# A transformer block on one core: normalised rows of three feed-forward chunks turned by VectorE instead of TensorE

## What was changed

Chunk 0 is still turned by TensorE. In chunks 1 to 3 the 16 transposes per chunk of TensorE (T) leave the ring; VectorE turns the rows in 16 instructions of 32 x 512 elements, SBUF to SBUF, behind the tiles 7, 8 and 9 of the chunk before, and ScalarE and VectorE then split them ahead of tile 10. The turned rows, and the attention output that shares their place, have two homes that alternate by chunk. The output projection moves from behind tile 7 to behind tile 5. The SiLU waits for the gate product alone, no longer for gate and up. At the start of chunk 0 two of the four high parts are made by VectorE, and the first gate product waits for the low parts one by one. Loads and small tiles move to go with this.

```diff
...
         R4 = cursor[0]
+        RX = R4 + 4 * (DT * ROWSTEP - FH % LINE)
+        RS = RX + 4 * CT * D
+        RY = R1 + -(-(RS - R1) // (4 * LINE)) * 4 * LINE
+        cursor[0] += 4 * LINE
         v_all = at("v_all", [P, BATCH * KV_HEADS * KT * HD], F32)
         RQ = cursor[0]
 
...
+        assert cursor[0] <= RS
+        region(RS)
+        sums = at("sums", [P, 8 * 2 * CHUNK // P], F32)
...
+        assert cursor[0] <= RY
+        region(RY)
+        qaug += [at(f"qaug{i}", [P, SEQ], F32R) for i in range(2, 4)]
         kaug += [at("kaug1", [P, SEQ], F32R)]
...
-        region(R4)
-        den = at("den", [P, DT, CHUNK], F32)
-        o_in = at("o_in", [P, DT, CHUNK], F32)
-        region(R4)
-        oh = at("oh", [P, DT, CHUNK], F32R)
-        ol = at("ol", [P, DT, CHUNK], F32R)
+        den, o_in, oh, ol, z2t, z2h, z2l = [], [], [], [], [], [], []
+        for i, start in enumerate((R4, RY)):
+            region(start)
+            den += [at(f"den{i}", [P, DT, CHUNK], F32)]
+            o_in += [at(f"o_in{i}", [P, DT, CHUNK], F32)]
+            region(start)
+            oh += [at(f"oh{i}", [P, DT, CHUNK], F32R)]
+            ol += [at(f"ol{i}", [P, DT, CHUNK], F32R)]
+            region(start)
+            z2t += [at(f"z2t{i}", [P, DT, ROWSTEP], F32)[:, :, CHUNK:2 * CHUNK]]
+            region(start)
+            z2 = at(f"z2_{i}", [P, DT, ROWSTEP], F32R)
+            z2h += [z2[:, :, 0:CHUNK]]
+            z2l += [z2[:, :, CHUNK:2 * CHUNK]]
+        AR = R1 + -(-(cursor[0] - R1) // (4 * LINE)) * 4 * LINE
+        region(RX)
         xz = at("xz", [P, CT, D], F32)
-        z2h = at("z2h", [P, DT, CHUNK + ROWGAP], F32R)[:, :, 0:CHUNK]
-        z2l = at("z2l", [P, DT, CHUNK + ROWGAP], F32R)[:, :, 0:CHUNK]
-        AR = cursor[0]
+        assert cursor[0] == RS
+        region(AR)
         act = [at(f"act{i}", [P, CHUNK], F32) for i in range(2)]
         region(AR)
         hl = [at(f"hl{i}", [P, CHUNK], F32R) for i in range(2)]
...
-        USES = [("G", h, h % 2) for h in range(8)] + [("O", 0, 0), ("O", 1, 1)] \
-            + [("G", 8, 0), ("G", 9, 1), ("G", 10, 0), ("T", 0, 1), ("T", 1, 0)]
+        USES = [("G", h, h % 2) for h in range(6)] + [("O", 0, 0), ("O", 1, 1)] \
+            + [("G", h, h % 2) for h in range(6, HT)]
         LAST_USES = [u for u in USES if u[0] == "G"]
         PER = len(USES)
-        AHEAD = 4
+        AHEAD = 2
+        O_LAST = USES.index(("O", 1, 1))
+        TURNED = {7: range(0, 4), 8: range(4, 10), 9: range(10, SQUARES * SQUARES)}
 
         def use_index(c, k):
             return AHEAD + PER * c + k
...
-                if c == 1:
-                    sp.wait_ge(s_full, 2)
                 if c > 1:
-                    sp.wait_ge(s_full, use_index(c - 2, 9) + 1)
+                    sp.wait_ge(s_full, use_index(c - 1, 0))
                 for kk in range(DT):
...
-                if c:
-                    sp.wait_ge(s_full, use_index(c - 1, 0))
+                if c == 1:
+                    sp.wait_ge(s_first2, 2)
+                if c > 1:
+                    sp.wait_ge(s_zt2, SQUARES * SQUARES * (c - 1))
...
             for c in range(CHUNKS):
                 load_x2(c)
+                if c == 0:
+                    load_xz(1)
+                    inverted_stored(TURNS - 1)
+                    load_o(1)
                 if c + 1 < CHUNKS:
-                    load_xz(c + 1)
-                    if c == 0:
-                        inverted_stored(TURNS - 1)
-                    load_o(c + 1)
                     store_x2(c + 1)
+                if c + 2 < CHUNKS:
+                    load_xz(c + 2)
+                    load_o(c + 2)
...
-            def turned(c, part, k, i):
-
-                a.wait_ge(s_full, k + 1)
-                for q in range(2):
-                    a.activation(z2h[:, 2 * part + q, :], slot(i, q), ACT.Copy).then_inc(s_zh2, 1)
+            def high_turned(c):
+
+                a.wait_ge(s_zt2, SQUARES * SQUARES * c)
+                for d in range(DT):
+                    a.activation(z2h[c % 2][:, d, :], z2t[c % 2][:, d, :], ACT.Copy).then_inc(s_zh2, 1)
 
             for r in range(2, TURN):
                 if r == TURN - 1:
-                    turned(0, 0, 2, -2)
+                    a.wait_ge(s_first2, 1)
+                    for d in range(2):
+                        a.activation(z2h[0][:, d, :], bank[d], ACT.Copy).then_inc(s_zh2, 1)
                 step(TURNS - 1, r)
 
 
...
             def gate(c, h, k, i):
                 n = HT * c + h
                 rows = rows_of(h)
-                a.wait_ge(s_full, k + 1)
+                a.wait_ge(s_gate, n + 1)
                 hidden_read(a, c, h)
                 a.activation(act[h % 2][0:rows, :], slot(i, 0)[0:rows, :], ACT.Silu).then_inc(s_silu, 1)
                 a.wait_ge(s_free, k + 1)
                 a.activation(hh[h % 2][0:rows, :], act[h % 2][0:rows, :], ACT.Copy).then_inc(s_hh, 1)
 
-            turned(0, 1, 3, -1)
             keep_o(TURNS - 1, 3)
...
                 for what, n, i in (LAST_USES if last else USES):
                     at_k = use_index(c, k)
                     if what == "G":
+                        if not last and n == HT - 1:
+                            high_turned(c + 1)
                         gate(c, n, at_k, i)
                         if not last and 1 <= n <= DT:
                             high_o(c + 1, n - 1)
-                    if what == "T":
-                        turned(c + 1, n, at_k, i)
                     k += 1
...
-            def low_turned(c, part, i):
-                for q in range(2):
-                    v.wait_ge(s_zh2, DT * c + 2 * part + q + 1)
-                    low = v.tensor_tensor(z2l[:, 2 * part + q, :], slot(i, q), z2h[:, 2 * part + q, :], ALU.subtract)
-                    if q:
-                        low.then_inc(s_free, 1)
+            xz_squares = xz[:, :, :].rearrange("p j (d n) -> p j d n", n=P)
+
+            def turn_squares(c, some):
+
+                turned = z2t[c % 2].rearrange("p d (j n) -> p j d n", n=P)
+                for k in some:
+                    rows, cols = (slice(SQUARE * q, SQUARE * (q + 1)) for q in divmod(k, SQUARES))
+                    if k == 0:
+                        v.wait_ge(s_z2, CT * (c + 1))
+                        v.wait_ge(s_full, use_index(c - 1, O_LAST) + 1)
+                    v.transpose(turned[cols, :, :, rows], xz_squares[rows, :, :, cols]).then_inc(s_zt2, 1)
+
+            def low_turned(c):
+                for d in range(DT):
+                    v.wait_ge(s_zh2, DT * c + d + 1)
+                    v.tensor_tensor(z2l[c % 2][:, d, :], z2t[c % 2][:, d, :], z2h[c % 2][:, d, :], ALU.subtract)                        .then_inc(s_zl2, 1)
...
             def hidden(c, h, k, i, means):
                 n = HT * c + h
@@ -1060,6 +1095,7 @@
                 if means:
                     v.wait_ge(s_st2, CT * (c + 2))
                 v.wait_ge(s_silu, n + 1)
+                v.wait_ge(s_full, k + 1)
                 v.tensor_tensor(act[h % 2][0:rows, :], slot(i, 1)[0:rows, :], act[h % 2][0:rows, :],
                                 ALU.mult).then_inc(s_free, 1)
...
-            v.wait_ge(s_score, 4 * STEPS)
-            v.wait_ge(s_pv, STEPS - 1)
-            for d in (0, 2, 3, 1):
-                if d == 1:
-                    v.wait_ge(s_pv, STEPS)
-                v.wait_ge(s_zh2, d + 1)
-                low = v.tensor_tensor(z2l[:, d, :], bank[d], z2h[:, d, :], ALU.subtract)
-                if d in (3, 1):
-                    low.then_inc(s_free, 1)
+            for part in range(2):
+                v.wait_ge(s_first2, part + 1)
+                for d in (2 * part, 2 * part + 1):
+                    if part == 1:
+                        v.tensor_copy(z2h[0][:, d, :], bank[d]).then_inc(s_zh2, 1)
+                    v.wait_ge(s_zh2, d + 1)
+                    v.tensor_tensor(z2l[0][:, d, :], bank[d], z2h[0][:, d, :], ALU.subtract).then_inc(s_zl2, 1)
             invert(TURNS - 1)
...
                 for what, n, i in (LAST_USES if last else USES):
                     at_k = use_index(c, k)
                     if what == "G":
-                        hidden(c, n, at_k, i, not last and n == 8)
-                        if not last and n == 9:
+                        if not last and n == HT - 1:
+                            low_turned(c + 1)
+                        hidden(c, n, at_k, i, not last and n == 7)
+                        if not last and n == 7:
                             norm2(c + 1)
+                        if not last and n in TURNED:
+                            turn_squares(c + 1, TURNED[n])
                     if what == "O":
                         add_x(c + 1, n, at_k, i)
-                    if what == "T":
-                        low_turned(c + 1, n, i)
                     k += 1
...
             def free_wait(c, k):
 
                 pe.wait_ge(s_free, use_index(c, 0) if k == 0 else use_index(c, k) - 1)
```

(103 more changed lines are left out.)

## The computation

```python
x = x + attention(layernorm(x), w_q, w_k, w_v, w_o)   # 32 heads of 16, 8 key/value heads, softmax
z = layernorm(x)
gate = z @ gate_w.T + (z @ gate_a.T) @ gate_b.T       # hidden width 1376, rank 16
up = z @ up_w.T + (z @ up_a.T) @ up_b.T
hidden = silu(gate) * up
x = x + hidden @ down_w.T + (hidden @ down_a.T) @ down_b.T
```

## Baseline

| what | value |
|---|---|
| median of 3 runs | 1174.84 us (1174.66 to 1174.9) |
| the profiled execution's own time | 1177.71 us |
| its span in the trace | 1175.9 us |
| TensorE (PE) busy over the span | 1149.0 us, 98% |
| TensorE weight loads (PEld) busy | 645.0 us, 55% |
| VectorE (DVE) busy | 791.8 us, 67% |
| ScalarE (ACT) busy | 687.1 us, 58% |
| GpSimd (POOL) busy | 195.5 us, 17% |
| share of TensorE in the chain that ended last | 93% |

### One profiled run, no edit

How to read it: one execution, slowest core, us unless ns; L and a number is a source line. 1 busy time by engine, 2 the same in 40 slices (tenths; PEclk the granted TensorE clock), 3 DMA queues, 4 the chain that set the end, 5 groups by cost and what they waited for, 6 DMA issues and landing times.

```text
span 1175.9 us, 20412 instructions
## 1 busy us (share of the span) xinstructions
PE 1149.0 (98%) x8331; PEld 645.0 (55%) x8331; DVE 791.8 (67%) x854; ACT 687.1 (58%) x1263; POOL 195.5 (17%) x228
## 2 busy tenths in 40 slices
PE   6999999999999999999999999999999999999998
PEld 5775333333333333333333333478888888888886
DVE  6667999999999999999999998321231133123112
ACT  3346888888888888888888887631112102111111
POOL 4261121211212121212121212011003001200000
PEclk9999999999999999999999999999999999999999
DMA  7743121122212121212121113240023005001000
GB/s 237 231 155 118 33 70 56 53 62 58 68 44 71 47 79 35 79 47 62 52 70 58 50 50 92 82 154 1 37 72 108 1 36 179 1 36 61 11 1 36
DMA packets 47197, 82.08 MB, mean 70 GB/s; under 512 B 14208, under 2 KB 15232, under 8 KB 46464
## 3 DMA queue, kind: packets, MB, share of 16 engines
q1 hardware_dynamic: 47104, 80.79, 21.9%
HBM read 52.71 MB, written 27.53 MB: 68 GB/s over the span
## 4 chain that ended last, share of the span: by engine, by line
PE 93%; DMA 2%; DVE 2%; ACT 1%; issue 1%; SPq 0%; ACTq 0%
PE psum L1249 27%; PE psum L1279 24%; PE psum L1123 13%; PE psum L1125 13%; PE psum L1124 13%; PE psum L1153 1%; DMA den<-inverted_sums 1%; DMA q_parts<-qp 1%; PE psum L1178 1%; DMA w_raw<-w_q 1%; PE psum L1349 1%; PE psum L1267 1%; DVE stats L897 0%; ACT w_sum L759 0%; PE psum L1135 0%
## 5 line engine op out<-in xcount | busy, mean ns | idle before, releaser
L938 DVE TENSOR_REDUCE negmax<-psum 128x1 f32<-128x1024 f32 x512 | 622.5, 1221 | 17.1 <-PE psum L1153 15.1
L823 ACT ACTIVATE probs<-psum 128x512 f32<-128x512 f32 x1024 | 556.2, 596 | 84.0 <-PE psum L1249 24.5
L1249 PE MATMUL psum<-qaug,kaug 50*128 50x512 f32 x1024 | 369.7, 446 | 0.3 <-ACT probs L823 0.3
L1153 PE MATMUL psum<-kaug,qaug 48*128 48x512 f32 x1024 | 366.8, 444 | 0.1
L1279 PE MATMUL psum<-probs,v_cur 128*32 128x256 f32 x3984 | 318.2, 391 | 7.3 <-issue 7.3
L1249 PEld LDWEIGHTS psum<-qaug,kaug 50*128 50x128 f32 x1024 | 149.8, 184 | 215.3 <-ACT probs L823 196.0
L868 ACT ACTIVATE act<-psum 128x512 f32<-128x512 f32 (+1 forms) x44 | 26.3, 598 | 281.3 <-PE psum L1125 281.3
L1063 DVE TENSOR_TENSOR act<-psum,act 128x512 f32<-128x512 f32 (+1 forms) x44 | 30.4, 691 | 237.5 <-ACT act L868 237.5
L1279 PEld LDWEIGHTS psum<-probs,v_cur 128*32 128x32 f32 x3984 | 79.2, 107 | 187.3 <-ACT probs L823 95.7
L1153 PEld LDWEIGHTS psum<-kaug,qaug 48*128 48x128 f32 x1024 | 149.0, 184 | 5.5 <-issue 3.7
L1123 PE MATMUL psum<-z2h,w_hi 128*128 128x512 f32 (+1 forms) x352 | 138.4, 393 | 1.4 <-DVE z2l L1089 1.4
(11 more groups left out here) (97 smaller groups left out, 833.7 us busy)
## 6 DMA issues: line engine op xcount, KB each, us to landing
qaug<-q_parts SPq DMA_DIRECT2D x192, 64.0 KB, 2.2
stage<-w_ffn SPq DMA_DIRECT2D x32, 260.0 KB, 2.7
q_parts<-qp SPq DMA_DIRECT2D x16, 512.0 KB, 3.1
o_sums<-o_raw SPq DMA_DIRECT2D x32, 256.0 KB, 2.1
kaug<-k_parts SPq DMA_DIRECT2D x96, 64.0 KB, 2.2
xin<-x SPq DMA_DIRECT2D x16, 256.0 KB, 3.8
qaug<-mrows SPq DMA_DIRECT2D x256, 2.0 KB
o_in<-o_sums SPq DMA_DIRECT2D x16, 256.0 KB
```

Source lines behind the costliest of these rows:

```text
L823: a.activation(probs[(r % 2) * 4 + s][:, :], bank[score_bank(r, n)], ACT.Exp, scale=SCALE)\
L938: v.tensor_reduce(negmax[pair % 2][:, col:col + 1], maxslot[q], AX_X, ALU.max, negate=True).then_inc(s_mred, 1)
L1153: ins = pe.matmul(maxslot[q][:, half * 512:(half + 1) * 512], qaug[pair % 4][rows, qt * P:(qt + 1) * P], kaug[pair // 2 % 2][rows, half * ...
L1249: pe.matmul(bank[score_bank(r, n)], kaug[pair // 2 % 2][rows, kt * P:(kt + 1) * P], qaug[pair % 4][rows, half * CHUNK:(half + 1) * CHUNK], ...
```

## On the chip

Change in run time: -0.56%.

| what | before | after |
|---|---|---|
| median of 15 runs each | 1176.46 us | 1172.03 us |
| lowest | 1174.15 us | 1169.65 us |
| the profiled execution's own time | 1177.71 us | 1169.65 us |
| its span in the trace | 1175.9 us | 1167.9 us |
| PE busy | 1149.0 us | 1142.7 us |

The ratio after to before is 0.9944, with a 95% interval of 0.992 to 0.9969, so between 3.6 and 9.4 us faster. Read on 1176.46 us the ratio itself is 6.6 us, while the medians differ by 4.4 and the lowest times by 4.5. The kernel before had executions of 1181.37, 1182.87, 1184.25 and 1189.59 us among its 15, the changed kernel one of 1189.81, a slow run that the ratio leaves out. 1172.03 us is 3.8 us above the predicted 1168.2 and near the upper end of its range.

A forecast was written before the change was run, and what follows sets the result against it. TensorE was taken to set the feed-forward time; 5.2 us for six blocks, 1.4 for chunk 0's start and 0.2 for the SiLU give 1174.8 - 6.8 = 1168.0. Predicted 1168.2 us, 8 in 10 between 1165.5 and 1172.5.

The forecast's parts named there:

- TensorE sets the time in the feed-forward part: Feed-forward part: TensorE busy 30.00 of 30.00 us, so whatever leaves its stream shortens the kernel if other engines deliver in time.
- A block costs 0.87 us, six 5.2: TensorE's stream in the feed-forward part: each block of eight transposes costs about 0.87 us, so removing six saves 5.2 us.
- The start of chunk 0 gains 1.4 us: Start of chunk 0: TensorE's 1.44 us idling for low parts goes, with the split shared by two engines.
- The earlier SiLU gains 0.2 us, once: Last tile: the earlier SiLU trims about 0.2 us off the wait.
- A turn takes 0.62 to 0.7 us: VectorE's added work: each of 16 turns takes 0.62 to 0.7 us, the last six 3.7 us.
- No wait, or a few tenths per chunk: Tile 10: hidden rows ready about when the covering 2.8 us of down product end, so TensorE waits at most tenths.
- Turns of twice the estimate, about 1179 us: Last six turns: at about 1.25 us each they end 3.7 us later, TensorE waits in three chunks; slower given 0.07.

## Review

### Why the kernel became some 4 us faster and not 6.8

**The main cause.** The changed kernel is faster because TensorE, which limits the whole feed-forward part, no longer does six blocks of eight transposes, and because it no longer idles for the low parts at the start of chunk 0. It is less fast than forecast because 3.2 of the 5.1 us that the blocks had cost came back as waiting: once in each of chunks 0 to 2 VectorE delivered the hidden rows of tile 10 late, since it was still at the turns and low parts of the next chunk. With the turns on VectorE and their deal behind tiles 7, 8 and 9 moved from 4, 6 and 6 to 6, 7 and 3, the feed-forward part took 391.22 us, in the changed kernel 394.41, and before 396.34. With all else of the change kept and TensorE turning the rows again it took 396.47.

**TensorE sets the time in the feed-forward part: right.** It stayed busy for 30.00 of 30.00 us within a chunk, and what left its stream there shortened the part by as much.

**A block costs 0.87 us, six 5.2: right.** With the turns dealt 6, 7 and 3, which removed the wait as well, the part is 396.34 - 391.22 = 5.12 us shorter, 0.85 us per block.

**The start of chunk 0 gains 1.4 us: right.** The stretch from chunk 0's transposes to its first gate matmul went from 5.18 to 3.67 us, by 1.51. With the old order of that work put back alone, it was 5.01 us.

**The earlier SiLU gains 0.2 us, once: right.** From the last tile 9 down product to the end took 9.26 us before, 9.0 after, and 8.98 with the early SiLU as the only change. In the rest of the feed-forward part it gains nothing (396.33 us with it alone, 396.34 before): there TensorE did not wait for the hidden rows in either.

**A turn takes 0.62 to 0.7 us: slightly too low.** It took 0.703 us, and six in a row 4.39, 0.73 each instead of the 3.7 us in all that were reckoned with. This did not show at the end: the six began at 855.05, 5.9 us ahead of the end of tile 10's products, and not the 5.4 us that were read from the kernel before. That the two errors made up for each other was luck.

The Trainium skill, "Vector Engine (DVE) Microarchitecture Reference", section "The reshape front-end and per-opcode configuration", says that the transpose sustains one element per cycle per lane. The trace agrees in kind: the same engine's passes over 512 float32 elements took 0.69 us beside 0.70 for a turn. "VectorE: DVE Perf Modes", section "The three transpose paths", of the same skill says that VectorE transposes only within 32 x 32 blocks. That is how the change is built here: 16 instructions per chunk (x48 in the trace), one for each pair of 32 source and 32 destination partitions.

**No wait, or a few tenths per chunk: wrong, and this is the step that failed.** The prediction expected VectorE to end the next chunk's low parts 1.5 us behind tile 10's products, and it was 1.6 (862.55 against 860.96). It then set this against the 2.8 us of tile 9's down product, which TensorE has to do meanwhile, and called it even. What VectorE and ScalarE still had to do behind the low parts is a chain of three: product 0.68, high part 0.63, low part 0.69 us, with hand-overs 2.1 us from 862.55 to 864.62. So the hidden rows came 1.6 + 2.1 = 3.7 us behind the products, and the cover lasted 2.8. TensorE idled 0.78 us, the matmuls behind the gap started more slowly as well, and the stretch of the two down products took 6.57 us where 5.51 would do, as they did with the turns dealt 6, 7 and 3: 1.06 us per chunk, 3.2 in all. A sum with this term would have been 6.8 - 3.2 = 3.6 us, near the 3.7 us that the traces show and the 4.4 by which the medians differ. That 1172.03 us still lies in the range of 1165.5 to 1172.5, by 0.5 us, and that the ratio of 0.9944 is the one of the forecast (1168.2 to 1174.8), does not bear out the sum, whose largest correction was missing. The base moved too: it was 1174.84 us in 3 runs and 1176.46 in 15.

| term | forecast, us | measured in the traces, us |
|---|---|---|
| six blocks off TensorE | -5.2 | -5.1 |
| wait before tile 10's down product | 0 | +3.2 |
| start of chunk 0 | -1.4 | -1.5 |
| last tile | -0.2 | -0.3 |
| sum | -6.8 | -3.7 |

The sum of the prediction gives 1168.0 us; its last line has 1168.2 without a term for the difference.

**Turns of twice the estimate, about 1179 us: it didn't come to that,** but the place that it named was right: the last six turns decide, and what VectorE is late there is paid by TensorE at tile 10.

**The two profiles show more than the change.** They differ by 8.0 us, and 4.3 of them lie ahead of the feed-forward part. In the profiled execution of the kernel before, TensorE waited 1.96 us near 732 us for an attention output (VectorE had waited 1.63 us for a load), and then ran at half clock for a while (0.83 from 730 to 740 us). The changed kernel with TensorE turning the rows again had 1.83 us and 0.80 in the same stretch, although it has the changed places in memory; the changed kernel itself had neither. From the last small transpose of attention to the end of the turning of chunk 0, these two took 40.1 and 41.5 us and the changed kernel 36.5, so 3.6 of the 4.3 us are this event. Reading the difference of the two spans as the effect of the change would have given about twice what the stretches show. The measured ratio, 0.9944 (0.992 to 0.9969), has 3.7 us just inside its interval. Whether the medians' 4.4 us hold some tenths that the stretches don't have, and whether the long executions (4 of 15 above 1181 us before, 1 of 15 after) became rarer by the change, stays open.

### What to carry to other kernels

When work moves from the limiting engine to one with much idle time, ask for the moment at which the other engine's next result is due, and add up everything between the moved work and that result: here three short operations of 0.7 us, left out of the sum, took back 3.2 of 5.1 us. Work without a deadline of its own, such as these turns, belongs as early as its inputs and the idle time allow, and the least of it right ahead of a result that the limiting engine waits for. Compare two traces stretch by stretch from the same landmarks, since spans of two single executions can differ by more than the change does.

### What the runs showed of the hardware

The granted clock of TensorE was at half speed in the midst of dense work. These are the stretches from 100 to 150 us of the kernel before, of the changed kernel with the turns dealt 6, 7 and 3 behind tiles 7, 8 and 9, and of the changed kernel with the old order of work at the start of chunk 0:

```profile
100.00:150.00 50.00, 49.22 (x397) 21.52 (x395) 45.09 (x42) 40.97 (x77) 8.15 (x14) 1.00 0.17 52
```

```profile
100.00:150.00 50.00, 49.19 (x319) 20.98 (x316) 38.14 (x35) 33.96 (x64) 7.67 (x12) 0.83 0.16 51
```

```profile
100.00:150.00 50.00, 49.21 (x278) 20.18 (x276) 33.63 (x32) 30.51 (x58) 7.63 (x12) 0.73 0.17 51
```

TensorE was busy for 49.2 of 50 us in all three, but only 319 and 278 matmuls fell into the stretch instead of 397. In the 40 us ahead of it TensorE had been busy for 39.7 us in all three. From 110 to 120 us, in which the clock fell in the second kernel, TensorE idled 0.51 us, and in the kernel before 0.47, where it did not fall. In between the clock was at the lower of its two levels, 1.2 instead of 2.4 GHz:

```profile
120.00:125.00 5.00, 5.00 (x32) 1.41 (x24) 3.13 (x3) 2.69 (x6) 0.00 (x0) 0.50 0.00 0
```

What it cost is read from attention's 32 small transposes, first and last start, in the changed kernel and in these two:

```profile
L954 DVE STREAM_TRANSPOSE msquares<-negmax x32: 200/200/211, 100.0 to 724.3; 128x32 f32<-128x32 f32 x32
```

```profile
L954 DVE STREAM_TRANSPOSE msquares<-negmax x32: 200/202/213, 101.7 to 733.3; 128x32 f32<-128x32 f32 x32
```

```profile
L957 DVE STREAM_TRANSPOSE msquares<-negmax x32: 200/202/213, 101.1 to 737.2; 128x32 f32<-128x32 f32 x32
```

These are 624.3, 631.6 and 636.1 us, so the half clock cost 7.3 and 11.8 us, and these two executions took 1175.56 and 1183.84 us where the lowest of their kernels are 1167.65 and 1171.07. Why the clock fell, the records of busy time do not show. The Trainium skill, "TensorE: Matmul & The Clock Gate", section "What's actually happening", ties the clock to how busy the engine has been recently. That fits the wait near 732 us, behind which the clock fell, and doesn't explain these stretches, ahead of which TensorE had idled for 0.3 of 40 us and then 0.51 us where the kernel before idled 0.47 at full clock.
